# A graph layer with two expert banks: slot arithmetic in PSUM, another order of the weights, and rows added by gathering transfers

**Profile.** How to read it: one execution, slowest core, us unless ns; L and a number is a source line. 1 busy time by engine, 2 the same in 40 slices (tenths; PEclk the granted TensorE clock), 3 DMA queues, 4 the chain that set the end, 5 groups by cost and what they waited for, 6 DMA issues and landing times.

```text
span 544.2 us, 7439 instructions
## 1 busy us (share of the span) xinstructions
PE 476.4 (88%) x2594; PEld 335.7 (62%) x2594; DVE 231.0 (42%) x559; ACT 180.8 (33%) x388; POOL 200.2 (37%) x217
## 2 busy tenths in 40 slices
PE   2788899989999998899999999999999799597760
PEld 2344458676756545665778777777778587474430
DVE  4889942213526274622200233201464955253352
ACT  2799662213200118202400433303543432333300
POOL 2103000371405223953169061411624928820422
PEclk9999999989999999999999999999999889799985
DMA  5999999959999698674062003030401413508735
GB/s 126 419 423 420 425 398 339 338 188 323 425 414 384 226 396 337 251 246 173 1 179 91 0 1 101 1 119 20 122 15 44 124 67 105 157 14 286 217 126 180
DMA packets 39636, 111.88 MB, mean 206 GB/s; under 512 B 6711, under 2 KB 12966, under 8 KB 31150
## 3 DMA queue, kind: packets, MB, share of 16 engines
q1 hardware_dynamic: 36558, 108.16, 54.4%
q0 software_dynamic: 3040, 3.22, 2.4%
HBM read 97.37 MB, written 13.98 MB: 205 GB/s over the span
## 4 chain that ended last, share of the span: by engine, by line
PE 67%; issue 9%; POOL 6%; DMA 6%; DVE 6%; ACT 3%; SPq 2%; DVEq 0%; POOLq 0%; ACTq 0%
PE ps L1431 14%; PE ps L1432 13%; PE ps L1433 13%; PE ps L1455 9%; PE ps L1790 9%; DMA ring<-in_L_gnn_basis_dram 3%; PE ps L1516 3%; POOL got L709 2%; PE ps L1635 2%; POOL w_lo L693 1%; DMA got<-y_dram,slot_u 1%; ACT h_tmp L1193 1%; POOL slot_dram L702 1%; PE ps L1439 1%; DMA back<-slot_dram 1%
## 5 line engine op out<-in xcount | busy, mean ns | idle before, releaser
L1455 PE MATMUL ps<-ring,sel_att 128*32 128x512 f32 x512 | 66.0, 602 | 6.8 <-DMA ring<-in_L_gnn_basis_dram 3.3
L693 POOL TENSOR_TENSOR w_lo<-unit_raw,w_hi 128x512 fp32r<-128x512 f32 x32 | 40.6, 1294 | 51.2 <-ACT w_hi L1323 37.2
L1431 PE MATMUL ps<-piece_hi,ht_hi 128*125 128x512 f32 x140 | 56.1, 401 | 0.8 <-PE ps L1433 0.6
L1433 PE MATMUL ps<-piece_hi,ht_lo 128*125 128x512 f32 x140 | 55.1, 394 | 0.0
L1432 PE MATMUL ps<-piece_lo,ht_hi 128*125 128x512 f32 x140 | 55.1, 394 | 0.0
L961 DVE SCALAR_TENSOR_TENSOR u_lo<-ps,gates,u_hi 125x512 fp32r<-125x512 f32 x20 | 15.0, 751 | 94.1 <-ACT u_hi L1341 94.1
L636 POOL CAST piece_hi<-piece_raw 128x512 fp32r<-128x512 f32 x28 | 19.9, 712 | 93.7 <-issue 69.4
L637 POOL TENSOR_TENSOR piece_lo<-piece_raw,piece_hi 128x512 fp32r<-128x512 f32 x28 | 37.8, 1350 | 13.6 <-issue 11.4
L811 DVE TENSOR_SCALAR oh_n<-iota_n,keys 125x626 f16<-125x626 f16 x100 | 37.9, 379 | 7.5 <-PE ps L1516 5.5
L1790 PE MATMUL ps<-u_hi,cf 125*125 125x512 f32 x100 | 39.9, 399 | 1.3 <-PE ps L1433 1.3
L1790 PE MATMUL ps<-u_lo,cf 125*125 125x512 f32 x100 | 39.4, 394 | 0.0
(11 more groups left out here) (324 smaller groups left out, 984.7 us busy)
## 6 DMA issues: line engine op xcount, KB each, us to landing
ring<-in_L_gnn_basis_dram SPq DMA_DIRECT2D x64, 1024.0 KB, 9.4
y_dram<-ybuf SPq DMA_DIRECT2D x24, 256.0 KB, 2.0
rel_dram<-stag SPq DMA_DIRECT2D x16, 256.0 KB, 8.9
w_raw<-rel_dram SPq DMA_DIRECT2D x8, 512.0 KB, 7.0
unit_raw<-in_L_ffn_W_sp_dram SPq DMA_DIRECT2D x16, 256.0 KB, 3.2
unit_raw<-in_L_ffn_W_fq_dram SPq DMA_DIRECT2D x16, 256.0 KB, 2.9
piece_raw<-in_L_mix_Wkqv_dram SPq DMA_DIRECT2D x3, 1024.0 KB, 9.1
piece_raw<-in_L_mix_W_dram SPq DMA_DIRECT2D x2, 1024.0 KB, 11.7
```

What stands on the lines that cost most here:

```text
L693: pool.tensor_tensor(lo, raw, hi.bitcast(F32), ALU.subtract).then_inc(unit_lo, 1)
L1431: pe.matmul(target, a_hi, b_hi, start=first, stop=False, skip_group_check=skip)
L1433: return pe.matmul(target, a_lo, b_hi, start=False, stop=last, skip_group_check=skip)
L1455: last = pe.matmul(ps[32 * c:32 * c + 32, rel_bank(ch), :], sel_att[:, ch // CHUNKS, g].rearrange("p r q -> p (r q)"), ring[slot][:, c * D ...
```

**Old kernel.**

- median of 3 runs: 541.99 us (541.56 to 545.17)
- the profiled execution: 545.96 us
- its span: 544.2 us
- busy: TensorE, VectorE, ScalarE, GpSimd: 88%, 42%, 33%, 37%
- share of the chain that ended last: TensorE: 67%
- VectorE's router and slot steps, `logit` to `block_ei`: 414.3 to 430.7 us
- the last block product on TensorE begins: 516.5 us
- the last matmul begins: 525.9 us

**Computes.**

```python
h = x + gnn(layernorm(x), edges, edge_type) + mix(layernorm(x))   # 625 nodes x 512
z = layernorm(h)

def bank(z, Wr, br, W1, b1, W2, b2):          # 8 experts, each row goes to one
    logits = z @ Wr + br
    probs  = softmax(logits)
    expert = argmax(probs)
    gate   = probs[expert]
    ...                                        # rows sorted into slots by expert
    hid = gelu(buf @ W1[e] + b1[e])            # 512 -> 128
    out = hid @ W2[e] + b2[e]                  # 128 -> 512
    return out[slot] * gate

out = h + gelu(z @ Ws1 + bs1) @ Ws2 + bs2 + bank(z, sp) + bank(z, fq)
```

**Patch.** Six things are done. The intermediate tiles of routing and slot arithmetic are placed in a free part of a PSUM bank; two steps fall away and a few are fused, and a `pick` stands between others. TensorE takes the router before most of the first `hidden`, which it does in parts, and takes fewer `hidden` before the later routing steps. The 34 units come in another order: shared weights and three of the second bank's second weights stand before the second bank's first weights, and `scatter(0)` stands before the last four units. The first bank's slot rows are transposed from `hidden(17)` on, ahead of each, where they came from `hidden(16)` on, behind each. Expert numbers are read into registers of TensorE from `hidden(8)` on, where each block read its own. `gather(0)` adds its rows to x1 in the transfer, where it wrote to `got[0]` and VectorE added them in the midst of the second bank's blocks.

```diff
-        UNITS = ([(1, 0, e) for e in range(E)] + [(2, 0, e) for e in range(E)] + [(1, 1, e) for e in range(E)] +
-                 [(1, 2, 0), (2, 2, 0)] + [(2, 1, e) for e in range(E)])
+        UNITS = ([(1, 0, e) for e in range(E)] + [(2, 0, e) for e in range(E)] + [(1, 2, 0), (2, 2, 0)] +
+                 [(2, 1, e) for e in range(3)] + [(1, 1, e) for e in range(4)] +
+                 [(2, 1, e) for e in range(3, E)] + [(1, 1, e) for e in range(4, E)])
...
-                    pool.indirect_dma_start(got[b][:, t, :], None, y_dram[b],
-                                            bass.IndirectOffsetOnAxis(ap=slot_u[:, t, b:b + 1], axis=0)
-                                            ).then_inc(got_fq[t] if b else got_sp, 16)
-            unit_rest(0, 2 * 4)
+                    rows = bass.IndirectOffsetOnAxis(ap=slot_u[:, t, b:b + 1], axis=0)
+                    if b:
+                        pool.indirect_dma_start(got_rows[:, t, :], None, y_dram[b], rows).then_inc(got_fq[t], 16)
+                    else:
+                        pool.indirect_dma_start(x1[:, t, :], None, y_dram[b], rows, compute_op=ALU.add).then_inc(got_sp, 16)
+            pool.wait_ge(bias_in, 16 * 5)
+            own_step(pool.tensor_copy(b1_hi[:], b1_raw[:]))
+            own_step(pool.tensor_tensor(b1_lo[:], b1_raw[:], b1_hi[:].bitcast(F32), ALU.subtract))
+            unit_rest(0, UNIT[2, 0, 0])
...
-            pool.wait_ge(hot_ready, 1)
-            unit_rest(2 * 4, 4 * 4)
-            pool.wait_ge(bias_in, 16 * 5)
-            own_step(pool.tensor_copy(b1_hi[:], b1_raw[:]))
-            own_step(pool.tensor_tensor(b1_lo[:], b1_raw[:], b1_hi[:].bitcast(F32), ALU.subtract))
+            unit_rest(UNIT[2, 0, 0], UNIT[2, 1, 3])
             own_step(pool.tensor_copy(out_b_hi[:], out_bias[:]))
             own_step(pool.tensor_tensor(out_b_lo[:], out_bias[:], out_b_hi[:].bitcast(F32), ALU.subtract))
             pool.wait_ge(route_t_ready, 1)
             own_step(pool.tensor_copy(route_hi[:], route_t[:]))
             pool.tensor_tensor(route_lo[:], route_t[:], route_hi[:].bitcast(F32), ALU.subtract).then_inc(route_split, 1)
-            unit_rest(4 * 4, 6 * 4)
+            unit_rest(UNIT[2, 1, 3], UNIT[1, 1, 4])
             scatter(0)
-            unit_rest(6 * 4, len(UNITS))
+            unit_rest(UNIT[1, 1, 4], len(UNITS))
             scatter(1)
             gather(0)
             gather(1)
...
+            def scratch(parts, at, *dims):
+                n = 1
+                for d in dims:
+                    n *= d
+                a = ps[0:parts, 2, at:at + n]
+                return a.rearrange("p (a b) -> p a b", a=dims[0]) if len(dims) == 2 else a
+            lg, score = scratch(TP, 96, 2 * NT, E), scratch(TP, 176, 2 * NT, E)
...
             pick(0)
+
             dve.wait_ge(route_mm, 1)
-            count_all = ps[0:TP, 2, NT * 2 * E:(NT + 1) * 2 * E]
-            own_step(dve.tensor_tensor(above[:], count_all.unsqueeze(2).to_broadcast([TP, 2 * E, NT]),
+            count_all = scratch(TP, NT * 2 * E, 2 * E)
+            above, need = scratch(TP, 96, 2 * E, NT), scratch(TP, 176, 2 * E)
+            ahead = scratch(TP, 192, 2 * E, E)
+            slot_v, slot_f = scratch(TP, 336, NT, 2 * E), scratch(TP, 416, 2 * NT)
+            past_block, passed, block_e = scratch(1, 426, 2 * E), scratch(1, 96, 2 * NB, E), scratch(1, 442, 2 * NB)
+            own_step(dve.tensor_tensor(above, count_all.unsqueeze(2).to_broadcast([TP, 2 * E, NT]),
                                        step_128[:].unsqueeze(1).to_broadcast([TP, 2 * E, NT]), ALU.is_gt))
-            own_step(dve.tensor_reduce(need[:], above[:], AX.X, ALU.add))
-            own_step(dve.tensor_tensor(ahead[:], need[:].rearrange("p (b e) -> p b e", b=2).unsqueeze(2).to_broadcast([TP, 2, E, E]),
-                                       lower_e[:].unsqueeze(1).to_broadcast([TP, 2, E, E]), ALU.mult))
-            own_step(dve.tensor_reduce(first_slot[:], ahead[:].rearrange("p b e f -> p (b e) f"), AX.X, ALU.add))
-            own_step(dve.tensor_tensor(past_block[:], first_slot[0:1, :], need[0:1, :], ALU.add))
-            own_step(dve.tensor_scalar(first_slot[:], first_slot[:], 128.0, -1.0, ALU.mult, ALU.add))
-            own_step(dve.tensor_tensor(slot_v[:], ps[0:TP, 2, 0:NT * 2 * E].rearrange("p (t e) -> p t e", t=NT),
-                                       first_slot[:].unsqueeze(1).to_broadcast([TP, NT, 2 * E]), ALU.add))
+            own_step(dve.tensor_reduce(need, above, AX.X, ALU.add))
+            for b in range(2):
+                step = dve.tensor_tensor(ahead[:, b * E:(b + 1) * E, :], need[:, b * E:(b + 1) * E].unsqueeze(1).to_broadcast([TP, E, E]),
+                                         lower_e[:], ALU.mult)
+            own_step(step)
+            own_step(dve.tensor_reduce(first_block[:], ahead, AX.X, ALU.add))
+            pick(1)
+            own_step(dve.tensor_tensor(past_block, need[0:1, :], first_block[0:1, :], ALU.add))
+            own_step(dve.scalar_tensor_tensor(out=slot_v, in0=first_block[:].unsqueeze(1).to_broadcast([TP, NT, 2 * E]), scalar=128.0,
+                                              in1=scratch(TP, 0, NT, 2 * E), op0=ALU.mult, op1=ALU.add))
+            own_step(dve.tensor_tensor(slot_v, slot_v, hot[:], ALU.mult))
+            own_step(dve.tensor_reduce(slot_f, ps[0:TP, 2, 336:416].rearrange("p (a e) -> p a e", e=E), AX.X, ALU.add))
+            own_step(dve.tensor_scalar(slot_u[:].rearrange("p t b -> p (t b)"), slot_f, -1.0, None, ALU.add))
             dve.wait_ge(route_tr, 1)
             own_step(dve.tensor_copy(route_t[0:2 * E, 0:4 * TP], ps[0:2 * E, 0, 0:4 * TP]))
             own_step(dve.tensor_copy(route_t[0:2 * E, 4 * TP:NODES], ps[0:2 * E, 1, 0:TP]))
-            dve.tensor_scalar(hot_t[:], route_t[0:2 * E, :], 0.0, None, ALU.is_gt).then_inc(route_t_ready, 1)
-            pick(1)
-            own_step(dve.tensor_tensor(slot_v[:], slot_v[:], hot[:], ALU.mult))
-            own_step(dve.tensor_reduce(slot_f[:].rearrange("p t b -> p (t b)"), slot_v[:].rearrange("p t (b e) -> p (t b) e", b=2), AX.X, ALU.add))
-            own_step(dve.tensor_copy(slot_u[:], slot_f[:]))
+            own_step(dve.tensor_scalar(hot_t[:, 0:4 * TP], ps[0:2 * E, 0, 0:4 * TP], 0.0, None, ALU.is_gt))
+            dve.tensor_scalar(hot_t[:, 4 * TP:NODES], ps[0:2 * E, 1, 0:TP], 0.0, None, ALU.is_gt).then_inc(route_t_ready, 1)
+            pick(2)
             for b in range(2):
-                last = dve.tensor_tensor(passed[:, b], block_id[:].unsqueeze(2).to_broadcast([1, NB, E]),
-                                         past_block[:, b * E:(b + 1) * E].unsqueeze(1).to_broadcast([1, NB, E]), ALU.is_ge)
-            own_step(last)
-            own_step(dve.tensor_reduce(block_e[:], passed[:].rearrange("p b k e -> p (b k) e"), AX.X, ALU.add))
-            own_step(dve.tensor_scalar(block_e[:], block_e[:], E - 1.0, None, ALU.min))
-            dve.tensor_copy(block_ei[:], block_e[:]).then_inc(slots_ready, 1)
+                step = dve.tensor_tensor(passed[:, b * NB:(b + 1) * NB, :], past_block[:, b * E:(b + 1) * E].unsqueeze(1).to_broadcast([1, NB, E]),
+                                         block_id[:].unsqueeze(2).to_broadcast([1, NB, E]), ALU.is_le)
+            own_step(step)
+            own_step(dve.tensor_reduce(block_e, passed, AX.X, ALU.add))
+            dve.tensor_scalar(block_ei[:], block_e, E - 1.0, None, ALU.min).then_inc(slots_ready, 1)
...
-            for m in range(2, 4 * NT):
+            for m in range(3, 4 * NT):
                 pick(m)
-                if 3 * NT < m < 3 * NT + 4:
-                    rest_of_block_rows(0, m - 3 * NT - 1)
+                if m > 3 * NT + 1:
+                    rest_of_block_rows(0, m - 3 * NT - 2)
...
-                if j == NB + 7:
-                    dve.wait_ge(got_sp, 16 * NT)
-                    for t in range(NT):
-                        dve.tensor_tensor(x1[:, t, :], x1[:, t, :], got[0][:, t, :], ALU.add).then_inc(dve_own, 1)
-                        n[0] += 1
+            dve.wait_ge(got_sp, 16 * NT)
             for t in range(NT):
                 dve.wait_ge(ffn_mm, t + 1)
-                dve.wait_ge(dve_own, n[0])
                 dve.tensor_tensor(x1[:, t, :], ps[0:TP, END[t], :], x1[:, t, :], ALU.add).then_inc(dve_own, 1)
                 n[0] += 1
             for t in range(NT):
                 dve.wait_ge(got_fq[t], 16)
                 dve.wait_ge(dve_own, n[0])
-                dve.tensor_tensor(x1[:, t, :], x1[:, t, :], got[1][:, t, :], ALU.add).then_inc(final_ready, 1)
+                dve.tensor_tensor(x1[:, t, :], x1[:, t, :], got_rows[:, t, :], ALU.add).then_inc(final_ready, 1)
...
+            unit_round(8, 9)
             split_x1t(NT - 1)
+            unit_round(9, 12)
...
-            unit_round(8, 20)
-            for t in range(NT - 1):
+            unit_round(12, 25)
+            for t in range(NT):
                 gated_rows(0, t)
-            unit_round(20, 24)
```

(101 more changed lines are left out.)

**Forecast.** TensorE was taken to bound the routed part (396 to 526 us), then a chain of copy, store, gather and addition the end; 542 - 6 - 7 - 4 - 1.5 is about 523 us, range 514 to 532.

**After the run.** Slower: a run takes 3.3% more time than it did.

The changed kernel takes 561.12 us (559.44 to 562.60), the kernel before 543.65 us (539.97 to 553.27) with the runs beside it: 1.0331 times as long, with a 95% interval of 1.0303 to 1.0359. It is slower by 3.3%, where the prediction said faster by 3.5%.

A forecast was written before the change was run, and what follows sets the result against it.

The forecast's parts named there:

- The head: Start of the routed part: earlier routing and shorter slot steps cut TensorE's 3.7 us selection waits and clock loss; 6 us.
- The slot rows: First bank's slot rows: TensorE's 7.3 us wait and about 2 us of clock go, weights 2 us late; 7 us gain.
- The tail: After the last block products: VectorE's wait and additions go, about 5 us, adding transfers give 1 back; 4 us gain.
- Expert numbers read earlier: TensorE's block products: expert numbers read into registers earlier save 1 to 2 us.
- The way to be slower that I named: Tail: gathers adding to x1 take several times longer, holding stores and second gather, 545 us; chance of slower 0.03.

**Why the prediction was wrong.**

The prediction was 523 us, faster by 3.5%; measured were 561.12 us against 543.65, slower by 3.3%. The main cause is a loop between TensorE and VectorE that the change closed: with ScalarE's and VectorE's copies of the transposed slot rows put back by one selection, and nothing else, the kernel took 543.2 us, 17.9 us less. The second is the gather that adds in the transfer: with plain transfers alone put back it took 550.6 us, 10.6 us less. With both put back it took 530.3 us.

**The head: right.** I said that routing earlier and shorter slot steps on VectorE would save 6 us. Counted from the same wait near 401 us, selection of the tenth hidden product begins after 37.4 us where it took 45.3: 7.9 us. The kernel before with nothing but the adding gather put in, whose head is the same, took 41.6 us in its trace, which makes it 4.2. No wait for the selection is left there, and the granted clock of 425 to 440 us rose from 0.85 to 1.00.

**The slot rows: the wait went as forecast, and a worse one came.** I said that the 7.3 us wait for the first bank's rows and 2 us of clock would go, against 2 us for late weights, and counted a gain of 7 us. Scatter began at 442.8 us (forecast 441), the rows were there in time, and the weights came 3.4 us late. The failed step is what stands behind that: I took the three transposes and hidden products after it as one busy stretch of TensorE, since its order doesn't change. I read where the copies moved and didn't follow who waits for them. The rows are transposed in three groups of four blocks, g = 0, 1, 2; ScalarE then writes their high part (`back_hi`), VectorE the rest (`back_lo`). Transpose g+1 needs VectorE's `back_lo` of group g. Before, VectorE did it after the selection of hidden 16+g, while TensorE ran hidden 17+g. Now it stands after the selection of hidden 17+g, and TensorE wants it before hidden 18+g: after hidden 17 it has nothing to do until one whole chain has run. The timelines of TensorE, VectorE and ScalarE in the changed kernel show one turn of it:

```profile
480.69 1.09 PE L1889 MATMUL ps<-ident,back 128*128 128x128 f32 x4 [3.95 <-issue]
482.42 0.76 PE L1435 MATMUL ps<-w_hi,ht_hi 128*125 128x512 f32 x1 [0.64 <-issue]
...
476.78 1.51 DVE L1010 SCALAR_TENSOR_TENSOR picked<-ps,hot,picked 125x128 f32<-125x128 f32 x4 [7.03 <-PE ps L1437]
478.32 0.29 DVE L1019 TENSOR_TENSOR picked<-picked,ps 125x128 f32<-125x128 f32 x1
479.90 0.69 DVE L1094 TENSOR_TENSOR back_lo<-ps,back_hi 128x512 fp32r<-128x512 f32 x1 [1.29 <-ACT back_hi L1403]
...
478.64 0.31 ACT L1395 ACTIVATE picked<-picked 125x128 f32<-125x128 f32 x1 [9.62 <-DVE picked L1019]
478.98 0.40 ACT L1397 ACTIVATE picked<-picked,gate_p 125x128 f32<-125x128 f32 x1
479.29 0.58 ACT L1403 ACTIVATE back_hi<-ps 128x512 fp32r<-128x512 f32 x1
```

The product of TensorE ends at 476.7 us; selection, bias, gelu, gate, high part and rest run one behind the other until 480.6 us, and at 480.7 us the next transpose starts. VectorE itself was idle for 7.0 us before its turn: neither engine is short of time, each waits for the other. There are three such stops of 4.0 us each, the third behind hidden 19. Behind each the clock falls to half. The twelve matmuls of a hidden product start 0.23 us apart at full clock, and most of those of hidden 18 and 19 start 0.43 us apart; the second and third four transposes take 1.09 us together where the first took 0.60; behind the third stop most matmuls of the product with the shared weights start 0.26 us apart, 0.15 at full clock. From hidden 15 to the first block product 42.0 us passed, and 23.4 us once the copies were back. Of the 18.6 us between them, 11.1 are less standing (13.3 and 2.2 us) and 7.5 less busy time for the same matmuls (28.7 and 21.2 us); no run takes the one away without the other.

Even without the loop this term was too large. With the copies back, head and slot rows together gave 9.5 us up to the first block product (6.7 against the trace with the adding gather put into the kernel before), where I had 13; the slot rows' part is 1.6 to 2.5 us and not 7. The 7.3 us were two waits, and only 6.0 us stood before the first bank's rows, the other 1.3 before the second bank's. The late weights took back 3.5 us and not 2. And no clock came back: the same 97 matmuls were busy for 21.5 us before and 21.2 then.

**The tail: the gain was there, its price was ten times too small.** I said that VectorE's wait of 5.7 us and additions of 3.1 us, which held back the last copies, were worth 5 us, and that adding transfers cost 1 us. The size of the gain is right: with plain transfers and no wait, the second gather starts 17.6 us after the first, where it took 22.1, a gain of 4.5 us. Its cause is less sure. The second bank's block products also came faster in the changed kernel, and with the adding gather put into the kernel before, where they didn't, the last copy came no earlier though VectorE's wait was gone. With adding transfers the changed kernel took 28.8 us between the gathers. The adding cost 11 us there, and 9 us with the copies back (27.8 and 18.6 us); of the whole time 10.6 and 12.9 us. I had no row for a transfer that adds, and put the price of crowding on it as if it were a plain one. Five of them alone, with nothing beside them, move the same 1.29 MB in 2080 packets instead of 1120 and land 9.4 us after issue instead of 5.6; beside the second bank's stores they land 10.4 to 16.9 us after it, and the stores are issued until 536.2 us, though the last block was copied at 521.8 us. GpSimd's command takes 2.0 us instead of 1.2. The Trainium skill, on the page "Collectives: The Full Stack", in "The bandwidth ceiling: the fold count and why AG ≠ RS ≠ AR", says of the addition in a ReduceScatter that it isn't the sum that costs but the second source: two read descriptors for each piece. The packet counts here go the same way, with 1.86 times as many; which of them read x1 no view shows.

**Expert numbers read earlier: the blocks came faster, and most of it was given back.** I said 1 to 2 us. The twelve copies of the first bank's blocks now take 8.4 us (498.1 to 506.5 us), 3.2 us less than before (489.6 to 501.2). From the first to the last of the second bank's products it is 8.5 us, before 11.8. No run puts the late reads back alone, so that they are the cause is argued, not shown. But the second bank's rows are read back on the same SyncE queue behind eight stores, at 504.2 us, and TensorE, done sooner, waits 3.8 us for them where it waited 1.3; behind the last block the stores and gathers set the end.

**The way to be slower that I named** was the adding gather, at 545 us, with a chance of 3%. Its mechanism is real, and set into the kernel before it gave 548.7 us, with an interval of the ratio from 0.999 to 1.023, so that there it isn't clear of no change. It alone wouldn't have turned this change into a loss: with the copies back in place and the adding gather kept the kernel stood at 543.2 us, level with the one before. The loop was in none of my terms and in none of my rivals.

**What to carry to other kernels.**

When a diff moves an engine's step by one place, write down for each wait of the busiest engine which instruction on the other engine ends it, and which of its own must have run before: a loop that needs the product just made costs the whole chain each time, here 4 us three times and 7.5 us of slower matmuls, though no engine does more work and the busiest one's order is the same. An idle row named "issue" can be such a wait; the row of the other engine that ends just before is the better witness. An addition moved from an idle VectorE (3.1 us in all) into the transfer is bought with DMA time, and this kernel's end is made of stores and gathers: the adding transfers put 9 to 11 us more between its two gathers.

**What the runs showed of the hardware.**

A gather that adds to rows in SBUF took 1.86 times the packets of a plain one (2080 and 1120 for 1.29 MB) and 1.7 times as long to land (9.4 and 5.6 us), with the DMA engines only half busy (a share of 0.50). GpSimd's command for it took 2.00 us against 1.21 us.

One small step of VectorE became much cheaper with two of its three tiles in PSUM. The sum of two rows of 16 (`past_block`), 0.82 us with its tiles in SBUF, took 0.16 us; the steps on 80 columns took 0.24 us in either place:

```profile
420.53 0.82 DVE L1061 TENSOR_TENSOR past_block<-first_slot,need 1x16 f32<-1x16 f32 x1
...
415.59 0.16 DVE L1070 TENSOR_TENSOR ps<-ps,first_block 1x16 f32<-1x16 f32 x1
```

The first row is of the kernel before, the second of the changed one. The Trainium skill, on the page "SBUF — State Buffer", in "SBUF: two separate sides", says that VectorE with two SBUF inputs and GpSimd reading SBUF hold one pair of ports in turns, the second standing still until the first is done. The rows fit: GpSimd split weights in both kernels at that moment, and in the kernel before the step ended at 421.35 us, within 0.1 us of the end of one split (an estimate: a group of four from 418.67 us, 1.31 us each). But a step just ahead with both inputs in SBUF (`ahead`, at 419.88 us) took only 0.29 us. No run here takes GpSimd's work away, so the cause of the 0.66 us is left open.
